# An LSTM step whose cell state is scanned, squashed and multiplied by halves, with a reordered spiking layer

**Profiler page.** One profiled execution on the slowest core, in us unless ns is written; L12 is line 12 of the kernel. 1 busy time (PEld: TensorE's weight loads), 2 busy tenths in 40 slices (PEclk: granted clock), 3 DMA queues, 4 the chain that ended last, 5 costly groups with the idle time before them and its releaser, 6 DMA issues.

```text
span 1927.2 us, 310684 instructions
## 1 busy us (share of the span) xinstructions
PE 1802.0 (94%) x135384; PEld 1620.0 (84%) x135384; DVE 1654.2 (86%) x10009; ACT 935.6 (49%) x5636; POOL 952.2 (49%) x4369
## 2 busy tenths in 40 slices
PE   8999999999999999999999999999999999999998
PEld 7888888888888888888888888888888888888887
DVE  5888888888888888888888888888888888888887
ACT  3454445444444444444444445444544454445443
POOL 4444444444445444544454445444545454444444
PEclk8999999999999999999999999999999999999999
DMA  2000000000000000000000000000000000000000
GB/s 73 3 3 3 3 3 3 3 3 3 3 3 2 3 3 3 2 3 3 3 3 3 3 3 3 3 3 3 2 3 2 3 2 3 2 3 3 3 3 3
DMA packets 75000, 8.62 MB, mean 4 GB/s; under 512 B 73984, under 2 KB 74112, under 8 KB 74624
## 3 DMA queue, kind: packets, MB, share of 16 engines
q1 hardware_dynamic: 74736, 7.38, 2.8%
q10 hardware_dynamic: 144, 0.20, 0.0%
HBM read 5.45 MB, written 2.10 MB: 4 GB/s over the span
## 4 chain that ended last, share of the span: by engine, by line
PE 63%; DVE 20%; ACT 12%; issue 4%; DMA 0%; DVEq 0%; SPq 0%; POOLq 0%
PE f_ps L217 14%; PE o_ps L227 13%; PE pair_ps L227 10%; PE i_ps L217 8%; PE rec_ps L217 7%; PE yfo_ps L251 5%; DVE h_pad L368 5%; ACT to L436 5%; ACT pair_ps L439 4%; DVE rec_ps L332 4%; DVE pair_ps L334 3%; PE gi_ps L251 3%; ACT f_ps L434 3%; PE yfo_ps L217 2%; DVE spikes L326 2%
## 5 line engine op out<-in xcount | busy, mean ns | idle before, releaser
L217 PE MATMUL f_ps<-wh_sb,h_pad 128*8 128x64 f32 x16384 | 421.5, 220 | 107.3 <-DVE h_pad L368 100.4
L227 PE MATMUL o_ps<-h_pad,wh_sb 128*32 128x2 f32 x32768 | 483.3, 174 | 1.7 <-issue 1.7
L227 PE MATMUL pair_ps<-h_pad,wh_sb 128*32 128x2 f32 x32768 | 465.1, 172 | 0.0
L227 PEld LDWEIGHTS pair_ps<-h_pad,wh_sb 128*32 128x32 f32 x32768 | 430.8, 111 | 0.1
L217 PE MATMUL rec_ps<-v_sb,spikes 128*2 128x64 f32 x16464 | 419.8, 219 | 4.7 <-issue 1.9
L426 ACT ACTIVATE tf<-rec_ps 128x4 f32<-128x4 f32 x1024 | 177.3, 173 | 500.6 <-DVE rec_ps L332 500.6
L217 PE MATMUL i_ps<-wh_sb,h_pad 128*8 128x64 f32 x16384 | 418.0, 219 | 0.0
L217 PEld LDWEIGHTS f_ps<-wh_sb,h_pad 128*8 128x8 f32 x16384 | 235.7, 89 | 207.9 <-DVE h_pad L368 198.1
L227 PEld LDWEIGHTS o_ps<-h_pad,wh_sb 128*32 128x32 f32 x32768 | 397.6, 108 | 2.0 <-issue 1.8
L462 POOL TENSOR_TENSOR drive<-decay,wy 128x4 f32<-128x4 f32 x1024 | 206.7, 202 | 170.6 <-DVE wy L312 73.3
L217 PEld LDWEIGHTS i_ps<-wh_sb,h_pad 128*8 128x8 f32 x16384 | 285.7, 90 | 0.0
(11 more groups left out here) (83 smaller groups left out, 2354.6 us busy)
## 6 DMA issues: line engine op xcount, KB each, us to landing
x_load<-x SPq DMA_DIRECT2D x257, 8.0 KB, 1.6
out<-out_unit SPq DMA_DIRECT2D x256, 8.0 KB, 1.4
wx_sb<-wx SPq DMA_DIRECT2D x1, 1024.0 KB, 4.8
wh_sb<-wh SPq DMA_DIRECT2D x1, 1024.0 KB, 7.0
eye_sb<-eye SPq DMA_DIRECT2D x1, 256.0 KB, 3.3
v_raw<-v SPq DMA_DIRECT2D x1, 256.0 KB, 3.6
noteye_sb<-noteye SPq DMA_DIRECT2D x1, 256.0 KB, 4.7
wt_raw<-wt SPq DMA_DIRECT2D x1, 256.0 KB, 4.9
```

Of the source, the lines that this page charges most:

```text
L217: last = nc.tensor.matmul(ps[C * j:C * j + rows, 0:HB], left(k), w[:, k, lo:lo + HB], start=start and k == 0, stop=k == HALVES - 1, skip_g ...
L227: last = nc.tensor.matmul(ps[C * j:C * (j + 1), m, cols], w[:, k, lo:lo + C], right(k), start=start and m == 0 and k == 0, stop=k == HALVE ...
```

**Old kernel.**

| what | value |
|---|---|
| time, median of 3 runs | 1927.36 us (1926.79 to 1928.32) |
| the profiled execution | 1928.98 us, span 1927.2 us |
| mean granted TensorE clock | 0.994 |
| busy: PE, VectorE, ScalarE, GpSimd | 1802.0, 1654.2, 935.6, 952.2 us |
| chain that ended last | PE 63%, VectorE 20%, ScalarE 12%, issue 4% |
| from the start of h at 900.2 us to that at 1118.8 us | 119 records, so 118 steps |
| there, VectorE's idle time before h until tanh of c | 30 times, 7.1 us, the longest 0.6 us |
| VectorE, time idle before f's transpose in the whole span | 6.2 us |

**Reference program.**

```python
def step(carry, xw_t):                       # LSTM; xW = x @ Wx + b
    prev_h, prev_c = carry
    a = xw_t + prev_h @ Wh
    i = jax.nn.sigmoid(a[:, :Hdim])
    f = jax.nn.sigmoid(a[:, Hdim:2 * Hdim])
    o = jax.nn.sigmoid(a[:, 2 * Hdim:3 * Hdim])
    g = jnp.tanh(a[:, 3 * Hdim:])
    next_c = f * prev_c + i * g
    next_h = o * jnp.tanh(next_c)
    return ((next_h, next_c), next_h)
...
def step(carry, wx_t):                       # spiking layer on y = x + lstm(x)
    ut, st = carry
    ut = a * (ut - st) + (1.0 - a) * (wx_t + st @ Vz)
    st = spike_boxcar(ut - THRESHOLD)        # 1 where positive
    return ((ut, st), st)
...
x = x + lstm(x, cond_1024)
x = x + spiking(x)
```

**Modification.** The scan is split in two, one for each half of the units, and the second half lies in g's PSUM bank. ScalarE takes tanh of c for each half, VectorE forms h for each half, and TensorE's first product waits for half 0, multiplies it, then waits for half 1. Since g's bank now also holds scanned c, the g product and the refill of g's seed wait until half of c is read. GpSimd forms `left` = threshold - decay - Wy, so that VectorE compares the product with it straight away and forms u behind the spikes; in one step of four GpSimd does this in two operations, with a third that prepares threshold - Wy for the others. Seeds lie side by side in two banks and are multiplied in another order. Most semaphores count two to a step (TICK). VectorE's loop holds 7 chunks, 36 passes.

```diff
-DVE_CHUNKS, DVE_FIRST, ACT_CHUNKS = 28, 3, 8
+DVE_CHUNKS, DVE_FIRST, ACT_CHUNKS = 7, 3, 8
...
-        it_ps, c_tanh = unit_ps[:, 0:HB], unit_ps[:, 2 * HB:2 * HB + KB]
+        it_ps, c_tanh = unit_ps[:, 0:HB], pair_ps[:, :, 2 * HB:2 * HB + BATCH]
-        scan_flat = unit_ps[:, HB:HB + 3 * KB]
-        scan = scan_flat.rearrange("p (m s) -> p m s", s=3)
+        scan_flat = pair_ps[:, :, HB:HB + 3 * BATCH]
+        scan = scan_flat.rearrange("p k (b s) -> p k b s", s=3)[:, :, :, 2]
+        y_ps, f_seed, o_seed = (yfo_ps[:, HB * n:HB * (n + 1)] for n in range(3))
+        g_seed, i_seed = (gi_ps[:, HB * n:HB * (n + 1)] for n in range(2))
...
             if s == 1:
-                pe_x(gi_ps, G, (1,)).then_inc(g_multiplied, STEPS)
-                pe.wait_ge(wy_ready, t0 + STEPS)
-                pe_x(yfo_ps, F).then_inc(f_multiplied, STEPS)
+                pe_x(g_seed, G, (1,)).then_inc(g_multiplied, CHUNK)
+                pe_x(i_seed, I).then_inc(i_multiplied, CHUNK)
             if s == 2:
-                pe.wait_ge(f_taken, t0 + STEPS)
-                pe_x(yfo_ps, O).then_inc(o_multiplied, STEPS)
-                pe.wait_ge(g_turned, t0 + STEPS)
-                pe_x(gi_ps, I).then_inc(i_multiplied, STEPS)
+                pe.wait_ge(wy_ready, w0 + CHUNK)
+                pe_x(f_seed, F)
+                pe_x(o_seed, O).then_inc(fo_multiplied, CHUNK)
...
-            pe.wait_ge(h_ready, t + 1)
-            product(f_ps, ROWS, lambda k: h_left(slot, k, at), wh_sb, False, F).then_inc(f_summed, 1)
+            for k, signal in enumerate((h0_ready, h1_ready)):
+                pe.wait_ge(signal, t + 1)
+                last = product(f_ps, ROWS, lambda k: h_left(slot, k, at), wh_sb, False, F, halves=(k,))
+            last.then_inc(f_summed, TICK)
...
+            if s > 0:
+                pe.wait_ge(forget_parts, TICK * t + 1)
             product_unit(g_ps, lambda k: h_of(slot)[:, k, :], wh_sb, G, slice(at, at + BATCH)).then_inc(ig_parts, 1)
...
-            nc.vector.tensor_tensor(by_half(u[:, :]), rec[:, :, 0:BATCH], by_half(drive[:, :]),
-                                    ALU.add).then_inc(u_ready, 1)
-            dve.wait_ge(u_ready, vv + 2)
-            nc.vector.tensor_scalar(spikes[:, :, slot, :], by_half(u[:, :]),
-                                    THRESHOLD, None, ALU.is_gt).then_inc(s_ready, 1)
+            nc.vector.tensor_tensor(spikes[:, :, slot, :], rec[:, :, 0:BATCH], by_half(left[:, :]),
+                                    ALU.is_gt).then_inc(s_ready, 1)
+            nc.vector.scalar_tensor_tensor(out=by_half(u[:, :]), in0=rec[:, :, 0:BATCH], scalar=THRESHOLD,
+                                           in1=by_half(left[:, :]), op0=ALU.add,
+                                           op1=ALU.subtract).then_inc(u_ready, 1)
...
-            nc.vector.tensor_tensor_scan(scan_flat, mul_line, add_line,
-                                         0.0, ALU.mult, ALU.add).then_inc(c_ready, 1)
+            for k, signal in enumerate((c0_ready, c1_parts)):
+                lanes = slice(3 * BATCH * k, 3 * BATCH * (k + 1))
+                nc.vector.tensor_tensor_scan(scan_flat[:, k, :], mul_line[:, lanes], add_line[:, lanes],
+                                             0.0, ALU.mult, ALU.add).then_inc(signal, 1)
...
-            dve.wait_ge(h_parts, 2 * (t + 1))
-            nc.vector.scalar_tensor_tensor(out=h_of(s + 1), in0=gate_o, scalar=1.0, in1=by_half(c_tanh),
-                                           op0=ALU.add, op1=ALU.mult).then_inc(h_ready, 1)
+            for k, (parts, signal) in enumerate(((h_parts, h0_ready), (c1_parts, h1_ready))):
+                dve.wait_ge(parts, t + TICK)
+                nc.vector.scalar_tensor_tensor(out=h_of(s + 1, k), in0=gate_o[:, k, :], scalar=1.0, in1=c_tanh[:, k, :],
+                                               op0=ALU.add, op1=ALU.mult).then_inc(signal, 1)
...
-                act.wait_ge(c_ready, t + 1)
-                nc.scalar.activation(c_tanh, scan[:, :, 2], ACT.Tanh, scale=0.5).then_inc(h_parts, 1)
+                for k, (ready, count, signal) in enumerate(((c0_ready, t + 1, h_parts), (c1_parts, TICK * t + 1, c1_parts))):
+                    act.wait_ge(ready, count)
+                    nc.scalar.activation(c_tanh[:, k, :], scan[:, k, :], ACT.Tanh, scale=0.5).then_inc(signal, 1)
...
+            act.wait_ge(forget_parts, w0 + CHUNK + 1)
             nc.scalar.activation(g_ps, g_next[:, :, 0:ROWS], ACT.Copy).then_inc(g_set, CHUNK)
...
-        def pool_drive(pool, slot, vv, behind=False):
...
-            nc.gpsimd.tensor_tensor(by_half(drive[:, :]), by_half(decay[:, :]),
-                                    wy[:, :, BATCH * slot:BATCH * (slot + 1)], ALU.add).then_inc(u_parts, 1)
+        def pool_left(pool, slot, v, behind=False):
+            pool.wait_ge(decay_ready, v + 1)
             if slot == 0:
+                nc.gpsimd.tensor_tensor(by_half(rest[:, :]), threshold[:, :, 0:BATCH], by_half(decay[:, :]),
+                                        ALU.subtract).then_inc(rest_ready, STEPS)
+                pool.wait_ge(rest_ready, v + STEPS)
+                pool.wait_ge(wy_ready, TICK * v + 2 * CHUNK)
+                nc.gpsimd.tensor_tensor(by_half(left[:, :]), by_half(rest[:, :]), wy[:, :, 0:BATCH],
+                                        ALU.subtract).then_inc(u_parts, 1)
+                nc.gpsimd.tensor_tensor(left_wy[:, :, :], threshold[:, :, :], wy[:, :, 0:ROWS],
+                                        ALU.subtract).then_inc(wy_left, STEPS)
+            else:
+                pool.wait_ge(wy_left, v - slot + STEPS)
+                if behind:
+                    pool.wait_ge(scan_parts, TICK * (v + LAG + 1))
+                nc.gpsimd.tensor_tensor(by_half(left[:, :]), left_wy[:, :, BATCH * slot:BATCH * (slot + 1)],
+                                        by_half(decay[:, :]), ALU.subtract).then_inc(u_parts, 1)
...
-            with nc.Fori(STEPS * DVE_FIRST, TIME - STEPS, STEPS * DVE_CHUNKS, engines=(mybir.EngineType.DVE,),
-                         hint_back_edge=True) as t0:
+            with nc.Fori(CHUNK * DVE_FIRST, TICK * TIME - CHUNK, CHUNK * DVE_CHUNKS, engines=(mybir.EngineType.DVE,),
+                         hint_back_edge=True, head_slot={mybir.EngineType.DVE: 0}) as w0:
```

More of the change, by code:

```diff
@@ L28 @@
 EARLY = LAG
+TICK = 2
+CHUNK = TICK * STEPS
 WARM_UPS, WARM_SEEDS, WARM_TAIL, WARM_COLS = 14, 2, 2, 512
-DVE_CHUNKS, DVE_FIRST, ACT_CHUNKS = 28, 3, 8
+DVE_CHUNKS, DVE_FIRST, ACT_CHUNKS = 7, 3, 8
 KB = HALVES * BATCH
@@ L113, in build @@
         rec = sb("rec", [128, HALVES, C])
-        drive = sb("drive", [128, KB])
+        threshold = sb("threshold", [128, HALVES, ROWS])
+        left_wy = sb("left_wy", [128, HALVES, ROWS])
+        rest = sb("rest", [128, KB])
+        left = sb("left", [128, KB])
         decay = sb("decay", [128, KB])
@@ L141, in last_h, with h_of @@
             return s if s else STEPS
-        def h_of(slot):
-            return h_pad[:, slot, :, PAD:PAD + BATCH]
+        def h_of(slot, k=slice(0, HALVES)):
+            return h_pad[:, slot, k, PAD:PAD + BATCH]
         h_chunk = h_pad[:, 1:STEPS + 1, :, PAD:PAD + BATCH].rearrange("p s k b -> p k s b")
@@ L195, in build @@
         scan_parts = sem("scan_parts")
-        c_ready = sem("c_ready")
+        c0_ready, c1_parts = sem("c0_ready"), sem("c1_parts")
         h_parts = sem("h_parts")
-        h_ready = sem("h_ready")
+        h0_ready, h1_ready = sem("h0_ready"), sem("h1_ready")
         y_ready = sem("y_ready")
@@ L204, in build @@
         decay_ready = sem("decay_ready")
+        rest_ready = sem("rest_ready")
+        wy_left = sem("wy_left")
         u_parts = sem("u_parts")
@@ L260, in pe_y @@
         def pe_y(pe, t0):
-            pe.wait_ge(y_ready, t0 + STEPS)
-            pe.wait_ge(o_turned, t0 + STEPS)
-            product(yfo_ps, ROWS, lambda k: y_new[:, k, :], wt_sb, True).then_inc(wy_summed, STEPS)
+            w0 = TICK * t0
+            pe.wait_ge(f_taken, w0 + CHUNK)
+            pe.wait_ge(o_turned, w0 + CHUNK)
+            pe.wait_ge(y_ready, w0 + CHUNK)
+            product(y_ps, ROWS, lambda k: y_new[:, k, :], wt_sb, True).then_inc(wy_summed, CHUNK)
         def pe_next(pe, s, t0):
+            w0 = TICK * t0
@@ L268, in pe_next @@
             if s == 0:
-                pe.wait_ge(x_doubled, t0 + 2 * STEPS)
-                pe.wait_ge(i_taken, t0 + STEPS)
-                pe_x(gi_ps, G, (0,))
+                pe.wait_ge(i_taken, w0 + CHUNK)
+                pe.wait_ge(g_turned, w0 + CHUNK)
+                pe.wait_ge(x_doubled, w0 + 2 * CHUNK)
+                pe_x(g_seed, G, (0,))
             if s == 1:
-                pe_x(gi_ps, G, (1,)).then_inc(g_multiplied, STEPS)
-                pe.wait_ge(wy_ready, t0 + STEPS)
@@ L285, in pe_rec @@
+                pe_x(f_seed, F)
+                pe_x(o_seed, O).then_inc(fo_multiplied, CHUNK)
+        def pe_rec(pe, s, t, lstm=True):
+            pe.wait_ge(s_ready, t + 1)
```

(219 more changed lines are left out.)

64 lines of the change are left out of this document (23 added, 41 removed).

**Forecast.** It took a latency loop of 1.85 us in each of 1024 steps to bound the kernel; 17 us from the halves less 2 us for new waits saved 15 us, giving 1912 us, between 1895 and 1932.

**After the run.** The edit cost 1.9% of the run time.

| | before | after |
|---|---|---|
| time, median | 1927.84 us (1926.79 to 1928.95) | 1963.48 us (1962.78 to 1965.56) |
| the profiled execution | 1928.98 us, span 1927.2 us | 1963.46 us, span 1961.6 us |

The changed kernel takes 35.6 us longer; the ratio is 1.0187, with a 95% interval of 1.0169 to 1.0204. The forecast was 15 us shorter.

The account below looks back on a forecast made before the run.

Parts of the forecast that it names:

- What bounds the kernel: One latency loop a step, 1.85 us from one h to the next, through products, transpose, tanh, scan and tanh of c.
- The gain of the halves: From scan to h: half the elements save 10 to 15 ns, tanh and h 2 to 4 ns each; 17 us in all.
- Half 1 was in time: At TensorE's f product: half 1 of h follows by about 0.08 us, half the product takes about 0.11 us.
- the term for new waits: Waits of g on half of c and of the spikes on GpSimd's longer work have little slack: 2 us taken off.
- The strongest way to a slower end: Half 1 or `left` late, about 10 ns a step, plus costlier loop edges: 1956 us; chance of slower 0.17.
- 36 dear loop edges: In VectorE's loop: 36 edges at 0.7 us each instead of nine, plus 19 us in the slower case.

**Why the prediction was wrong.**

**The main cause.** The changed kernel is 35.6 us slower because, in each step, VectorE's add ahead of the scan no longer waits for tanh of f itself. A separate semaphore instruction in front of it does, and the add starts 103 to 132 ns after that tanh has ended, where it was 32 ns before. With the other waits moved onto an instruction ahead and the add waiting for the tanh itself, the changed kernel took 1914.55 us for 1963.48: the placement of this one wait costs 48.9 us, 48 ns a step (some 1.3 us of it is a cheaper entry into VectorE's loop). The other way round, the kernel before with this wait taken off the add took 2037.82 us for 1927.81. All the rest of the change is worth 13.3 us of gain. That this is near the 15 us of the forecast is partly luck, as the forecast had no term for entering the loop, which cost 4.0 us where the add waits for the tanh itself (5.4 in the changed kernel).

The Trainium skill, Perfetto Trace Analysis, section Identifying Dependency Chains, says that an instruction with waits on several engines may get EventSemaphore instructions in front of it with the additional conditions; this trace shows just that. By the Trainium skill, Perfetto Trace Analysis, section Per-engine timelines, an instruction of VectorE is decoded and then waits in a queue. By the same section of the Trainium skill, an instruction that only the sequencer runs holds the sequencer until it is released, and the next is decoded behind it. The trace agrees with that: the record of the separate wait starts 37 ns after the tanh's end (1006.566 to 1006.603 us) and the add another 66 ns later, while an add that carries this wait itself starts 32 ns after the tanh's end.

**What bounds the kernel** was read rightly: one latency loop a step, through h, the f and i products, the transpose, tanh, scan, tanh of c. From h to the transpose of f it stayed at 689 ns (693 to 701 before), though VectorE got two more operations.

**The gain of the halves** was said to be 17 ns a step. Averaged over steps 60 to 1000, the way from the scan to the next transpose of f took 1115 ns before, 1100 in the changed kernel and 1112 with its halves joined again: 12 to 15 ns a step, so this term was somewhat too large. (Joined, the changed kernel took 1981.92 us, 18.4 us more; 8 ns a step ahead of the scan and a cheaper loop entry are part of that difference.) In steps 1 to 3 of a chunk scan to tanh of c fell from 226 to 212 ns; in step 0 it was 231, with the first scan at 194 ns instead of 179 while GpSimd's doubling of x ran beside it, a cause that wasn't tested. Half 1 was in time, as said.

**The step that failed** is the term for new waits, put at 2 us. It looked for waits that come late: g's product for half of c, the spikes for GpSimd's `left`. Neither counts, by these two groups of the changed kernel: TensorE's idle time ahead of g's product is 0.0 us, and VectorE's idle time ahead of the spikes is 9.3 us in all (36.7 before), 0.5 of it waiting for `left`.

```profile
L238 PE MATMUL pair_ps<-h_pad,wh_sb 128*32 128x2 f32 x32768 | 464.6, 173 | 0.0
```

```profile
L352 DVE TENSOR_TENSOR spikes<-rec,left 128x4 f32<-128x4 f32 x1024 | 168.0, 164 | 9.3 <-POOL left L505 0.5
```

What it left out is that rewriting counters changes which instruction carries which wait. The add's wait is written with `t + TICK` in place of `2 * (t + 1)`. Before, an operation that computes a register stood just ahead of the add and carried the other wait, which is full by then; in the changed kernel it is gone, and the add carries that wait. That its going is the reason is read from the records and wasn't tried by itself. The path had 32 ns to spare there (66 ns from the add's end to the scan, of which 34 are needed), so an add 71 to 100 ns later makes the scan 42 to 71 ns later.

**The strongest way to a slower end** was named as half 1 or `left` coming late and 36 dear loop edges, with 1956 us. The time is near it and the reason is another. The edges cost no more than before: the step at an edge takes 81 ns more, 3.0 us in all, where the fewer edges before took 389 ns each, 3.2 us in all, and 9 code fetches are on the page for 114. A price was paid once, on entering the loop. VectorE's waits after have this line, and the windows around it show TensorE's granted clock (after the busy times of PE, PEld, DVE, ACT and POOL):

```profile
DVE h_pad L404 <- issue: 3.3, 1, 3.3
```

```profile
36.00:44.00 8.00, 6.60 (x514) 5.84 (x500) 6.17 (x42) 4.17 (x26) 4.04 (x19) 1.00 0.03 4
44.00:52.00 8.00, 5.38 (x272) 5.38 (x276) 3.93 (x28) 1.51 (x11) 2.10 (x10) 0.59 0.03 4
52.00:60.00 8.00, 7.44 (x564) 6.68 (x560) 6.81 (x48) 4.19 (x27) 4.05 (x19) 0.99 0.03 3
```

VectorE stood 3.3 us at the loop's first instruction: its branch is recorded at 42.97 us and what follows at 46.23. Code fetches start at 43.3 and 44.1 us, but that they are the cause wasn't tested. TensorE had nothing to do meanwhile, and its granted clock then was at the lower level, 1.2 GHz, from 45.4 to 52.2 us. The four steps from 41.0 us on took 5.4 us more than such steps take later. By step 48 the changed kernel was 7.5 us behind; the slower steps explain 1.5 of it (48 x 31 ns), the entry 5.4.

**The ledger.** Averaged over steps 60 to 1000 a step is 31 ns longer: 46 ns more from f's transpose to the scan, where the late add lies, and 15 ns less from the scan to the next transpose of f, where the halves work. Over 1000 steps that is 31 of the 35.6 us. The loop's entry adds 5.4, and what comes behind step 1000 is 2.7 us shorter; these two were not undone by themselves.

**What to carry to other kernels.**

When an instruction waits for two things, make sure that the one which comes last is the wait that the instruction itself carries, and put the others on an earlier instruction; a separate wait in front of it delayed it by 71 to 100 ns a step here and cost 49 us in all. After any change to counters, registers or semaphores compare the compiled waits of the instructions on the critical loop, and in the profile look for an operation that starts later after the end of its last input than it did before. A good change can hide behind such an accident: the halves shortened each step by 12 to 15 ns in a kernel that came out 35.6 us slower.

**What was not expected of the hardware.**

A separate wait costs more in some forms than in others: from its record to the operation behind it were 66 ns with one wait and 95 ns where that instruction held two (2.821 to 2.916 us, the last step of a chunk), and 101 to 116 ns where it also counted up a semaphore (in the kernel before with the tanh's wait taken off the add); that the counting is the cause wasn't tried. Satisfied waits, carried by instructions in the shadow of a transpose, cost nothing that the trace shows: with one more such instruction in each step, and the add waiting for the tanh itself, the add started 32 ns after the tanh, as before. And a stall of 3.3 us at a loop's entry was followed by 6.8 us at half of TensorE's clock.
